# One attention block and feed-forward kernel: a new order of the steps from the eleventh on

**Profile.** One profiled execution on the slowest core, in us unless ns is written; L12 is line 12 of the kernel. 1 busy time (PEld: TensorE's weight loads), 2 busy tenths in 40 slices (PEclk: granted clock), 3 DMA queues, 4 the chain that ended last, 5 costly groups with the idle time before them and its releaser, 6 DMA issues.

```text
span 1109.1 us, 22331 instructions
## 1 busy us (share of the span) xinstructions
PE 1062.8 (96%) x8956; PEld 988.8 (89%) x8956; DVE 645.4 (58%) x1313; ACT 628.0 (57%) x1304; POOL 292.1 (26%) x352
## 2 busy tenths in 40 slices
PE   9887899999999998899999999999999999999997
PEld 8886789999999988789999999999999999999997
DVE  4677667777777777777664333236555654344333
ACT  5646667777776666676754544444444444444443
POOL 3667544445444444542210001100000000000000
PEclk9999999999999999999999999999999999999999
DMA  6121011110011004002111211141112111123111
GB/s 218 41 72 38 20 38 38 39 38 21 19 38 38 21 20 151 20 20 95 39 38 38 75 37 37 38 150 38 37 38 74 37 38 37 57 61 105 56 56 37
DMA packets 29514, 58.50 MB, mean 53 GB/s; under 512 B 3426, under 2 KB 19812, under 8 KB 28388
## 3 DMA queue, kind: packets, MB, share of 16 engines
q1 hardware_dynamic: 29412, 57.09, 15.9%
HBM read 44.89 MB, written 12.19 MB: 51 GB/s over the span
## 4 chain that ended last, share of the span: by engine, by line
PE 79%; DVE 9%; POOL 5%; ACT 3%; issue 2%; DMA 1%; DVEq 0%; SPq 0%; ACTq 0%; POOLq 0%
PE psum L1069 24%; PE psum L1070 23%; PE psum L1071 23%; PE psum L1213 2%; DVE probs L980 2%; DVE row_max L973 2%; PE psum L1241 1%; DVE fh_lo L842 1%; PE psum L1188 1%; PE psum L1279 1%; POOL x_lo L487 1%; ACT fh_hi L650 1%; POOL oT_lo L547 1%; PE psum L1325 1%; POOL h_rstd L572 1%
## 5 line engine op out<-in xcount | busy, mean ns | idle before, releaser
L842 DVE TENSOR_TENSOR fh_lo<-psum,fh_hi 128x496 fp32r<-128x496 f32 x256 | 172.5, 674 | 334.6 <-ACT fh_hi L650 334.5
L1069 PE MATMUL psum<-we_hi,fh_hi 128*128 128x256 f32 x1024 | 289.7, 283 | 3.9 <-DVE fh_lo L842 3.5
L1070 PE MATMUL psum<-we_lo,fh_hi 128*128 128x256 f32 x1024 | 288.6, 282 | 0.0
L1071 PE MATMUL psum<-we_hi,fh_lo 128*128 128x256 f32 x1024 | 288.4, 282 | 0.0
L646 ACT ACTIVATE psum<-psum,b1T 128x496 f32<-128x496 f32 x168 | 108.9, 648 | 246.1 <-PE psum L1071 246.1
L1069 PE MATMUL psum<-x_hi,we_hi 128*128 128x248 f32 (+1 forms) x688 | 231.0, 336 | 2.5 <-DVE fh_lo L842 2.5
L1070 PE MATMUL psum<-x_lo,we_hi 128*128 128x248 f32 (+1 forms) x688 | 228.2, 332 | 0.0
L1071 PE MATMUL psum<-x_hi,we_lo 128*128 128x248 f32 (+1 forms) x688 | 227.9, 331 | 0.0
L1069 PEld LDWEIGHTS psum<-we_hi,fh_hi 128*128 128x128 f32 x1024 | 194.1, 190 | 12.7 <-DVE fh_lo L842 4.9
L1070 PEld LDWEIGHTS psum<-we_lo,fh_hi 128*128 128x128 f32 x1024 | 193.9, 189 | 6.0
L1071 PEld LDWEIGHTS psum<-we_hi,fh_lo 128*128 128x128 f32 x1024 | 194.6, 190 | 0.0
(11 more groups left out here) (145 smaller groups left out, 1844.9 us busy)
## 6 DMA issues: line engine op xcount, KB each, us to landing
x_hi<-x_spill SPq DMA_DIRECT2D x21, 496.0 KB, 3.5
x_lo<-x_spill SPq DMA_DIRECT2D x21, 496.0 KB, 4.5
x_raw<-in_xT_dram SPq DMA_DIRECT2D x15, 496.0 KB, 3.5
we_raw<-in_w_dram SPq DMA_DIRECT2D x6, 1024.0 KB, 7.4
x_spill<-x_hi SPq DMA_DIRECT2D x16, 248.0 KB, 2.5
x_spill<-x_lo SPq DMA_DIRECT2D x16, 248.0 KB, 2.7
out_dram<-resid SPq DMA_DIRECT2D x16, 192.0 KB
resid<-in_w_dram SPq DMA_DIRECT2D x2, 1024.0 KB, 6.7
```

Source lines behind the costliest of these rows:

```text
L842: nc.vector.tensor_tensor(fh_lo[:, i % SLOTS, :, 0:S], ps_f_clips(i), fh_hi[:, i % SLOTS, :, 0:S].bitcast(F32), ALU.subtract).then_inc(f_l ...
L1069: nc.tensor.matmul(dst, lhs_hi, rhs_hi, start=first, stop=False)
L1070: nc.tensor.matmul(dst, lhs_hi, rhs_lo, start=False, stop=False)
L1071: return nc.tensor.matmul(dst, lhs_lo, rhs_hi, start=False, stop=last)
```

**Old kernel.**

| | before |
|---|---|
| median of three runs | 1110.42 us (1108.87 to 1110.75) |
| profiled execution, its own time | 1110.98 us |
| span of the profiled execution | 1109.1 us |
| TensorE (PE) busy | 1062.8 us, 96% |
| VectorE (DVE) busy | 645.4 us, 58% |
| ScalarE (ACT) busy | 628.0 us, 57% |
| GpSimd (POOL) busy | 292.1 us, 26% |

**Task.**

```python
# x: 64 clips x 125 frames x 256; the last frame of a clip is dropped, 62 rows a clip are left
pair = concatenate([x[:, 0::2, :], x[:, 1::2, :]], axis=-1)          # 512 columns
h = layernorm(tanh(pair @ Wd.T + bd) @ Wp.T + bp) * gamma + beta      # 256 columns

# attention over the 62 rows of a clip, 16 heads of 16 columns, latent of 64 columns
xn = layernorm(h)
q, latent = xn @ Wq, (xn @ Wk + xn @ Wv) @ W_down_kv
k, v = latent @ W_up_k, latent @ W_up_v
scores = clip(clip(q k^T * scale) * decay)
h = h + (softmax(scores) @ v) @ Wo

# feed-forward: 4 experts of 1024 hidden columns, all computed, mixed by a gate of each row
y_e = relu(layernorm(h) @ W1[e] + b1[e]) @ W2[e] + b2[e]
out = h + sum_i w_i * y_(s + i - 1) % 4                               # w_i from sigmoid(xn2 @ Wu + bu)
```

**Patch.** From step 10 on (steps counted from 0) every engine runs a new list, `late_step`. On TensorE a step begins with the transposed probabilities and sums of tile s-5, then come the first layer, the transposed second norm, the head outputs of tile s-5, and only then the scores of tile s-4. Keys come directly behind the scores, queries in the second half; the projection moves ahead of the values, with one second layer and, while there are any, a tile of the front end between head outputs and projection. The scores now wait for the copy of the transposed probabilities of the same step, and the sums' spreading over columns (`spread_sums`) moves to the end of ScalarE's list. ScalarE, VectorE and GpSimd follow in their lists; VectorE scales the head outputs ahead of the clip of the new scores.

Step 7 (FAST) gets the order of the earlier steps (`ramp` is now s <= FAST), with its front-end tiles in another bank. Operations, their sizes and their numbers stay as they were. Most of the remaining diff puts existing blocks into functions; the lists of steps 0 to 6, 8 and 9 keep their order nearly.

TensorE, with the condition of the shorter order and the loop:

```diff
-    return 5 if t >= 2 * (FAST - 1) else 7 if t % 2 and t < 8 else 0
+    return 5 if t >= 2 * FAST else 7 if t % 2 and t < 8 else 0
 
...
                 after(pe, h_ok, gi - 1 if gi < KF * FAST else gi)
-                if gi >= KF * FAST:
-                    after(pe, y_cent, ys)
+                if ys > 2 * FAST:
+                    pe.wait_ge(y_cent, ys)
...
                 n, e, pair, c, f = unit(i)
                 after(pe, f_lo_ok, f_before(i) + 1)
+                if i == 0:
...
                 pe.wait_ge(xn_ok, 2 * p + 2)
                 after(pe, k_exp_ok, p)
+                after(pe, q_ok, p)
...
 
             def turn_second(n6, n3):
+                if not tile_in(n6):
+                    return
                 pe.wait_ge(xn2_ok, n6 + 1)
                 after(pe, v_ok, min(n3, TILES))
+                if n6 + 6 > SPARSE:
+                    after(pe, inv_T_ok, min(n6 + 2, TILES))
                 if n6 == 0:
                     pe.wait_ge(wkvd_lo_ok, 2)
                 for k in range(KD):
                     last = nc.tensor.transpose(ps_xT[:, k * P:(k + 1) * P], xn2[:, k * P:(k + 1) * P], ident[:, :])
                 last.then_inc(xn2_turned, 1)
...
+            def scores(n4, turned):
+                if not tile_in(n4):
+                    return
+                pe.wait_ge(q_ok, n4 // 2 + 1)
+                pe.wait_ge(k_exp_ok, n4 // 2 + 1)
...
+                                                    q_sb[rows, m, 2 * (n4 % 2) + clip, :],
+                                                    k_exp[rows, m, 2 * (n4 % 2) + clip, :, :].rearrange("p h k -> p (h k)"), start=True, stop=True)
...
+            def turn_probs(n5, clipped):
+                if not tile_in(n5):
+                    return
+                pe.wait_ge(probs_ok, n5 + 1)
...
+                last.then_inc(p_turned, 1)
+
+            def turn_sums(n5, split):
+                if not tile_in(n5):
+                    return
+                pe.wait_ge(inv_x_ok, n5 + 1)
+                after(pe, x2_lo_ok, min(split, TILES))
+                after(pe, v_ok, min(n5 + 2, TILES))
+                for m in range(KD):
+                    last = nc.tensor.transpose(ps_inv[:, m, :], inv_x[:, m, :, :, :].rearrange("p o h d -> p (o h d)"), ident[:, :])
+                last.then_inc(inv_turned, 1)
+
+            def queries(p, keyed):
+                if p is None:
+                    return
+                pe.wait_ge(lat_lo_ok, p + 1)
+                after(pe, k_exp_ok, keyed)
+                if p == 0:
+                    pe.wait_ge(wq_lo_ok, 1)
+                for m in range(KD):
+                    for k in range(KD):
+                        last = split_product(ps_qk[:, m, :], wq_hi[:, k, m * P:(m + 1) * P], wq_lo[:, k, m * P:(m + 1) * P],
+                                             xnT_hi[:, k, :], xnT_lo[:, k, :], k == 0, k == KD - 1)
+                last.then_inc(q_sum, 1)
+
...
+            def values(n3):
+                if not tile_in(n3):
+                    return
+                pe.wait_ge(lat_lo_ok, n3 // 2 + 1)
+                after(pe, x2_lo_ok, n3 - 2)
+                after(pe, inv_T_ok, n3 - 1)
...
+            def keys(p, queried):
+                if p is None:
+                    return
+                after(pe, q_ok, queried)
+                pe.wait_ge(lat_lo_ok, p + 1)
...
+            def late_step(s):
+                n3, n4, n5, n6 = s - 3, s - 4, s - 5, s - 6
+                ua, ub, uc, ud = unit_slots(s)
+                dense = s >= DENSE
+                turned = turned_groups(s)
+                ym = y_tiles(s)[2]
+                p = lat_pair(s)
+                turn_probs(n5, n5 + 1)
+                latent(p)
+                turn_rows(turn_pair(s))
+                turn_sums(n5, n6)
+                first_layer(ua)
+                turn_second(n6, n3)
+                head_sums(n5)
+                scores(n4, n5 + 1)
+                if p is not None:
+                    keys(p, 0)
+                front_end(ym, turned[0] if turned[0] is not None else GROUPS)
+                first_layer(ub)
+                second_layer(ua - 1)
+                project(n5)
+                values(n3)
+                hidden(turned[0], y_before(s + 1))
+                if p is not None:
+                    queries(p, p + 1)
+                if dense:
+                    second_layer(ua)
+                first_layer(uc)
+                second_layer(ub if dense else ua)
+                first_layer(ud)
+                if dense:
+                    second_layer(uc)
+                hidden(turned[3], y_before(s + 1))
+
             def step(s):
                 n3, n4, n5, n6 = s - 3, s - 4, s - 5, s - 6
                 ua, ub, uc, ud = unit_slots(s)
                 dense = s >= DENSE
-                ramp = s < FAST
+                ramp = s <= FAST
...
                     hidden(turned[1], 0)
                 else:
...
                 nc.tensor.matmul(psum[:, 7, 0:P], ones[:, :], ones[:, :], start=True, stop=True)
-            for s in range(LAST_STEP + 1):
+            for s in range(SPARSE + 1):
                 step(s)
+            for s in range(SPARSE + 1, LAST_STEP + 1):
```

ScalarE:

```diff
+            def expand_keys(p, scored):
+                if p is None:
+                    return
+                after(act, sc_sum, min(scored, TILES))
+                act.wait_ge(k_sum, p + 1)
+                if p == 0:
+                    act.wait_ge(ld_small, 16 * 6)
...
+            def copy_probs(n5):
+                if not tile_in(n5):
+                    return
+                act.wait_ge(p_turned, n5 + 1)
+                if n5 == 0:
+                    act.wait_ge(wq_lo_ok, 1)
+                    act.wait_ge(wo_lo_ok, 1)
...
+                last.then_inc(pT_ok, 1)
+
+            def copy_sums(n5):
+                if not tile_in(n5):
+                    return
+                act.wait_ge(inv_turned, n5 + 1)
+                after(act, oT_ok, n5)
+                nc.scalar.activation(inv_T[:, :, :], ps_inv, ACT.Copy).then_inc(inv_T_ok, 1)
+
+            def copy_queries(p, n4):
+                if p is None:
+                    return
+                act.wait_ge(q_sum, p + 1)
+                after(act, sc_sum, min(n4 + 1, TILES))
+                nc.scalar.activation(q_sb[:, :, :, 0:S], ps_qk.rearrange("p m (b t) -> p m b t", t=S), ACT.Copy).then_inc(q_ok, 1)
+
...
+            def spread_sums(n4):
+                if not tile_in(n4):
+                    return
+                act.wait_ge(inv_ok, n4 + 1)
+                after(act, inv_turned, n4)
+                for m in range(KD):
...
+
...
+            def late_step(s):
+                n3, n4, n5, n6 = s - 3, s - 4, s - 5, s - 6
+                turned = turned_groups(s)
+                ua, ub, uc, ud = unit_slots(s)
+                copy_probs(n5)
+                round_latent(lat_pair(s))
+                round_rows(turn_pair(s))
+                copy_sums(n5)
+                ffn_hidden(ua)
+                round_second(n6)
+                round_heads(n5)
+                expand_keys(lat_pair(s), n4 + 1)
+                split_x(next_x(s))
+                if s == Y_END + 1:
+                    act.wait_ge(y_sum, TILES)
+                for i in we1_parts(s):
+                    split_we(1, i)
+                ffn_hidden(ub)
+                hidden(turned[0])
+                copy_values(n3)
+                exponents(n4)
+                ffn_hidden(uc)
+                copy_queries(lat_pair(s), n4)
+                ffn_hidden(ud)
+                spread_sums(n4)
+                gate_exponents(gate_pair(s))
+                hidden(turned[3])
```

VectorE, and behind it GpSimd:

```diff
+            def late_step(s):
+                n4, n5, n6 = s - 4, s - 5, s - 6
+                ua, ub, uc, ud = unit_slots(s)
+                ym = y_tiles(s)[2]
+                latent_lo(lat_pair(s))
+                rows_lo(turn_pair(s))
+                if s < DENSE and s % 2 == 0 and s >= 10:
+                    add_output((s - 10) // 2)
+                if s >= DENSE:
+                    add_output(unit(ua)[0] - 1)
+                second_lo(n6)
+                ffn_lo(ua)
+                scale_heads(n5)
+                clip_scores(n4)
+                rows_stats(norm_pair(s))
+                y_center(ym)
+                ffn_lo(ub)
+                row_maxima(n4)
+                shift_scores(n4)
+                second_stats(n5)
+                row_sums(n4)
+                ffn_lo(uc)
+                rows_scale(norm_pair(s))
+                y_scale(ym)
+                logits(n6)
+                second_scale(n5)
+                ffn_lo(ud)
+                if gate_pair(s) is not None:
+                    gate_weights(gate_pair(s))
...
+            def late_step(s):
+                n4, n5 = s - 4, s - 5
+                turned = turned_groups(s)
+                ym = y_tiles(s)[2]
+                heads_lo(n5)
+                decay_scores(n4)
```

(130 more changed lines are left out.)

332 lines of the change are left out of this document (151 added, 181 removed).

**Predicted.** TensorE was taken to set the end, through its idle time and clock: 1110.4 - 6.5 - 1.5 - 1.5 + 1.5 = 1102.4 us. Expected 1102 us, 8 times in 10 between 1095 and 1110.

**Effect.** Slower: a run takes 1.1% more time than it did.

The changed kernel takes 1123.41 us (1121.14 to 1124.14) against 1109.64 us of the kernel before, a ratio of 1.0114 with a 95% interval of 1.0099 to 1.0128: slower by about 13 us. The profiled execution spans 1120.8 us and shows a granted clock of 0.992 (before: 0.991). The forecast was 1102 us.

A forecast was written before the change was run, and what follows sets the result against it.

The forecast's parts named there:

- The waits of the light steps: TensorE's idle time once hidden groups have run out: 3.81 and 5.23 us from 420 to 480, 2.50 us from 510 to 600.
- waiting for the head outputs: Projection waits for the head outputs' low part, 7.5 us in five times; work moved into that gap saves 6.5 us.
- the feed-forward's low part: TensorE's waits for the feed-forward's low part, 3.8 us, should about halve, saving 1.5 us.
- the clock: Granted clock of 0.94 in the second 30 us stretch from 420 to 480: returns 1.8 us, of which 1.5 counted.
- New close hand-overs: Scores wait for the same step's probabilities copy, spread sums come just ahead of their transposes; 1.5 us charged.
- The rival that the prediction named: Each of 16 full steps waits 0.8 us for new hand-overs: 12.8 against 9.5 us gained, 1114 us; slower overall 0.12.
- Step 7's new order: Step 7 given the order of the earlier steps; its effect on the time was left at zero.

**Why the prediction was wrong.**

**The main cause.** GpSimd makes the low parts of x and of the weights of expert 1 (counted from 0) by subtractions. The change moved them close behind the decay of the scores. There they start just ahead of VectorE's subtraction of the row maxima from the scores (the shift) and hold it up: it took 2.86 to 2.88 instead of 1.19 us in each even step from 10 to 22, 1.98 to 2.29 us in steps 27 to 30. VectorE runs its list in order, so the low part of the step's last feed-forward unit ends 18.35 us after the step began (16.34 us before), and TensorE's first layer in the next step, which needs that PSUM bank, waits. The odd steps from 11 to 23 grew from 16.64 to 18.14 us. With the two subtractions replaced by writing zeros, and every list left in the changed order, the kernel took 1107.99 us, a ratio of 0.9969 to the kernel before instead of 1.0114; its span was 1107.0 instead of 1120.8 us. By the starts of the steps 8.5 us of these 13.8 us come back in steps 11 to 24 and 5.5 us in steps 25 to 34. Of the 5.5 us, 1.35 us lie in step 31, where no shift was long: the granted clock there was 0.93 in the changed kernel and 1.00 with zeros. Whether the stalls brought that low clock is not shown.

**Why moving the subtractions, or moving the awaited operation, did not show it.** With the subtractions behind the second norm the kernel took 1124.66 us, no less than the changed kernel, because they then held up the front end's scaling (1.55 instead of 0.40 us) on the same list. With the subtractions at the beginning of the next step it took 1117.88 us: the shift and the scaling were short, but the gate's weights were held up, and the keys waited for what stood behind them. With the awaited low part directly behind the row sums and the subtractions left in place it took 1126.33 us; the wait for the low part went away, and other waits for results behind the long shift or the moved operation took its place. With the subtractions behind the second norm and the low part directly behind the row sums, so that the overlap falls behind the awaited operation, it took 1113.12 us. The loss was a stall ahead of awaited operations, and each single move kept or found such a stall.

The Trainium skill, page SBUF — State Buffer, section "Who interferes with whom", says that a VectorE instruction with two SBUF inputs contends with a GpSimd instruction that reads SBUF, not with one that only writes it, and that the shared ports are an exclusive lock for which the order of issue decides who is blocked. The traces agree in three places: the shift (two SBUF inputs) ended 1.06 us after the subtraction on GpSimd that had started first, the row sums (one input) ran beside such a subtraction in 1.19 us as ever, and the memory fill overlapped the shift by 0.40 us at no cost.

**The waits of the light steps are saved.** The light steps are those from 26 on, without hidden groups of the front end. The prediction counted 6.5 of 7.5 us of waiting for the head outputs, 1.5 us for the feed-forward's low part and 1.5 us for the clock. The first was right in direction and most of its size: the wait for the low part of the head outputs fell from 7.5 to 2.4 us. The other two did not come. The wait for the feed-forward's low part rose from 3.8 to 8.1 us, 5.6 us of waiting for exponents came new, and the granted clock between 450 and 480 us stayed at 0.94. (The price of the clock was about right: with the early part of the change alone, step 28 ran at a granted clock of 1.00 instead of 0.89 and took 14.41 instead of 15.90 us.) Steps 25 to 34 became 8.4 us longer in all. With zeros for the two subtractions 2.9 us of this remain, with 7.3 us of waiting for the feed-forward's low part and 2.4 us for exponents between 390 and 660 us. So a smaller part belongs to the new order itself. One reading of these waits is that the scores start later in the step, and the circle from scores over clip, decay, maximum, shift and exponents back to the transposed probabilities does not fit as well into a short step. The share is measured; this reason was not tested.

**New close hand-overs, charged at 1.5 us.** This is the step that failed. It looked for new waits where TensorE's own list has them (the copy of the probabilities, the spread sums) and not at the end of VectorE's list or at what GpSimd runs beside VectorE. From step 11 on the changed kernel lost 21 us, and 13.8 us of its span came back when those subtractions were replaced by writing zeros. The spread sums did cost 1.4 us between 210 and 380 us; the feed-forward's low part, which was not counted, cost more. TensorE's waits in that stretch of the changed kernel (us, times, longest):

```profile
PE psum L1228 <- DVE fh_lo L940: 3.9, 5, 0.8
PE psum L1400 <- ACT inv_x L788: 1.4, 5, 0.3
PE psum L1389 <- ACT probs L760: 0.7, 4, 0.2
```

Before, the one wait there was 1.2 us for the head outputs. The rival that the prediction named, full steps that wait 0.8 us each for those hand-overs, 12.8 us in all, and end at 1114 us, had the right place and nearly the right sum (10.8 us in steps 11 to 24) but the wrong wait: it is in every second step, after an even step with a subtraction beside the shift. The order of the lists hinted at it in advance: the subtraction for x began 3.3 us after the start of the shift before, and the diff puts it close behind the decay.

**Step 7's new order, left at zero.** Wrong as well, in the other direction. The kernel before with the early part of the change alone took 1102.21 us, a ratio of 0.9920 (0.9903 to 0.9938): about 9 us. 7.6 us of this were there at the start of step 11 and 1.5 us came in step 28 with the higher clock; from there on no step gave any of it back. The early part is more than step 7: it also puts GpSimd's subtraction for x earlier in the first steps. Of 8.3 us of lead at the start of step 8, 4.9 us were there when step 7 began, and TensorE's 7.8 us of waiting for that subtraction in the first 90 us were gone. How the lead divides between the two edits, and how much of it is clock (0.95 before and 1.00 with the early part between 54 and 90 us), was not tested. Without the early lead the changed kernel would have lost about 21 us.

**The sum as measured**, by the starts of the steps in the traces: -9.25 us to the start of step 11, +14.0 us that writing zeros gives back (8.5 in steps 11 to 24, 5.5 in steps 25 to 34, of which 1.35 us are the clock in step 31), and about +7 us from the new order and what else differs (2.25, 2.9 and, after step 34, 1.9 us), in all +11.8 us. The cause of these 7 us stays open; the last 1.9 us are there in every run with the new order.

**What to carry to other kernels.**

When a step is reordered for the busiest engine, follow the list of each helper engine to its last awaited operation, and see which operations of VectorE and GpSimd will then run side by side: a new neighbour can cost more than the wait that the order removes. A good place for GpSimd's free work is beside VectorE operations that read PSUM (the feed-forward's low part kept 0.68 us beside a subtraction) or that nothing awaited stands behind. To make the operation that frees the next step's bank earlier is not a cure by itself: without any overlap it cost time (1112.02 against 1107.99 us), since other awaited operations then came later. To test such an overlap, replace the operation by one that reads nothing; here each single move of it left a stall.

**What the runs showed of the hardware.**

- In these traces the operation of the two engines that started later was the one held up. In the kernel before, GpSimd's first subtraction for the weights started at the same moment as the shift: it took 2.34 instead of 1.28 us, the shift kept its 1.19 us.

```profile
435.83 2.34 POOL L512 TENSOR_TENSOR we_lo<-we_raw,we_hi 128x512 fp32r<-128x512 f32 x1 [1.49 <-ACT we_hi L660]
439.47 1.28 POOL L512 TENSOR_TENSOR we_lo<-we_raw,we_hi 128x512 fp32r<-128x512 f32 x1
```

```profile
435.83 1.19 DVE L980 TENSOR_TENSOR probs<-probs,row_max 128x992 f32<-128x992 f32 x1
```

With the subtractions behind the second norm, the low part of the front end's hidden layer on GpSimd started 0.70 us after the shift: it took 1.03 instead of about 0.67 us, the shift 1.19 us.

```profile
232.09 1.19 DVE L1056 TENSOR_TENSOR probs<-probs,row_max 128x992 f32<-128x992 f32 x1
...
232.79 1.03 POOL L506 TENSOR_TENSOR hT_lo<-hT,hT_hi 128x248 fp32r<-128x248 f32 x1 [1.17 <-ACT hT_hi L669]
```

- Even an operation of two columns is held up: of the four operations for the gate's weights (128 x 2 each) the first started 0.31 us after a subtraction on GpSimd and took 2.03 us, until that subtraction ended; the four took 2.60 us together, and 0.86 us where no subtraction ran beside them.
